# Sliding-window attention with a product-key expert layer on eight cores: first tile in another order, expert slots in groups of two

**Profiler page.** One profiled execution on the slowest core, in us unless ns is written; L12 is line 12 of the kernel. 1 busy time (PEld: TensorE's weight loads), 2 busy tenths in 40 slices (PEclk: granted clock), 3 DMA queues, 4 the chain that ended last, 5 costly groups with the idle time before them and its releaser, 6 DMA issues.

```text
span 3391.6 us, 39584 instructions; the slowest of 8 cores (3377.5 to 3391.6 us)
## 1 busy us (share of the span) xinstructions
PE 1711.9 (50%) x12016; PEld 953.5 (28%) x12016; DVE 1622.3 (48%) x3912; ACT 1851.8 (55%) x3375; POOL 1040.8 (31%) x1050
## 2 busy tenths in 40 slices
PE   6363654545455454645546455464554546455322
PEld 4332322223233232323223233232332223233100
DVE  3546354463544536345464544646345463544522
ACT  3274654747456474654746547474564646556333
POOL 1233332333323233333332333333332333333331
PEclk9676777677677676776667777666776767777555
DMA  9899999999999999999999999999999999999997
GB/s 176 135 171 170 173 169 173 169 172 170 169 174 169 172 169 169 174 169 173 169 171 172 169 173 169 175 170 168 174 169 174 169 172 172 169 171 169 171 170 134
DMA packets 158756, 573.69 MB, mean 169 GB/s; under 512 B 18000, under 2 KB 20048, under 8 KB 157264
## 3 DMA queue, kind: packets, MB, share of 16 engines
q0 software_dynamic: 150624, 550.57, 99.8%
q1 hardware_dynamic: 7920, 20.59, 1.8%
HBM read 1113.20 MB, written 8.39 MB: 331 GB/s over the span
## 4 chain that ended last, share of the span: by engine, by line
DMA 58%; PE 14%; DVE 13%; issue 9%; ACT 4%; POOL 2%; DVEq 1%; another core or an unknown queue 0%; POOLq 0%; ACTq 0%
DMA gb<-expd,fi 57%; PE psU L343 5%; DVE gb L669 3%; POOL gb L868 2%; PE psA L429 2%; DVE diag L683 2%; ACT gb L568 2%; PE psA L523 2%; PE psB L315 2%; DVE idx L793 1%; DVE val L789 1%; PE psA L315 1%; DMA wq<-wqd 1%; DVE pk L809 1%; DVEq L55 1%
## 5 line engine op out<-in xcount | busy, mean ns | idle before, releaser
L568 ACT ACTIVATE gb<-gb 128x1024 bf16<-128x1024 bf16 x1024 | 1081.1, 1056 | 1281.3 <-DVE gb L669 1180.4
L868 POOL DMA_INDIRECT gb<-expd,fi x1024 | 1028.5, 1004 | 2314.9 <-PE psU L343 2039.1
L669 DVE TENSOR_TENSOR gb<-gb,xn 128x1024 bf16<-128x1024 bf16 x1024 | 707.5, 692 | 1406.5 <-DMA gb<-expd,fi 1318.6
L343 PE MATMUL psU<-gb,diag 128*128 128x512 bf16 x2048 | 723.9, 517 | 680.6 <-DVE diag L683 679.5
L343 PEld LDWEIGHTS psU<-gb,diag 128*128 128x128 bf16 x2048 | 236.2, 123 | 1087.4 <-issue 1011.3
L492 PE MATMUL psT<-ident,att 128*128 128x128 bf16 x720 | 81.3, 269 | 240.4 <-ACT att L559 187.6
L683 DVE TENSOR_TENSOR diag<-ident,hw 128x512 bf16<-128x512 bf16 x256 | 177.2, 692 | 43.9 <-DVE hw L674 40.2
L568 ACT ACTIVATION_READ_ACCUMULATOR gb<-gb 128x1 f32 x1024 | 192.5, 188 | 0.0
L429 PE MATMUL psA<-qe,picks 128*128 128x448 bf16 (+1 forms) x256 | 87.6, 473 | 106.1 <-ACT qe L559 106.1
L492 PEld LDWEIGHTS psT<-ident,att 128*128 128x128 bf16 x720 | 60.5, 121 | 279.6 <-issue 278.4
L523 PE MATMUL psA<-wo,qT 128*128 128x512 bf16 x256 | 83.8, 488 | 101.5 <-ACT qT L559 101.5
(11 more groups left out here) (146 smaller groups left out, 2422.2 us busy)
## 6 DMA issues: line engine op xcount, KB each, us to landing
gb<-expd,fi POOLq DMA_INDIRECT x1024
xr<-xh SPq DMA_DIRECT2D x18, 512.0 KB, 11.2
out<-xr SPq DMA_DIRECT2D x16, 512.0 KB, 9.5
wp<-wpd POOLq DMA_DIRECT2D x4, 1024.0 KB, 78.5
wq<-wqd POOLq DMA_DIRECT2D x8, 256.0 KB, 17.9
wk<-wkd POOLq DMA_DIRECT2D x2, 1024.0 KB, 31.7
wv<-wvd POOLq DMA_DIRECT2D x2, 1024.0 KB, 44.7
wo<-wod POOLq DMA_DIRECT2D x2, 1024.0 KB, 56.7
```

Of the source, the lines that this page charges most:

```text
L343: m = e.matmul(psU[:, 512 * half:512 * (half + 1)], diag[:, 128 * (s % (2 * GS)):128 * (s % (2 * GS) + 1)], gb[:, 2048 * b + 1024 + 512 * ...
L568: e.activation(out=gd, in_=gd, func=AF.Copy, accum_out=hid[:, k:k + 1]).then_inc(*hid_ok.up((t, k)))
L669: e.tensor_tensor(out=gd, in0=gd, in1=xn[:, D * (t % 2):D * (t % 2 + 1)], op=AO.mult).then_inc(*dot_ok.up((t, k)))
L868: e.indirect_dma_start(out=gb[:, 2048 * b:2048 * (b + 1)], out_offset=None, in_=expd[:, :], in_offset=IndirectOffsetOnAxis(ap=fi[:, 64 * ( ...
```

**Timings so far.**

- time, median of 3: 3392.84 us (3388.29 to 3394.8)
- profiled execution: 3393.21 us, span 3391.6 us
- cores: 3377.5 to 3391.6 us
- busy: PE, PEld: 1711.9 us (50%), 953.5 us (28%)
- busy: VectorE, ScalarE, GpSimd: 1622.3 us (48%), 1851.8 us (55%), 1040.8 us (31%)
- DMA: 573.69 MB, mean 169 GB/s; software queue 550.57 MB, 99.8% of 16 engines
- chain that ended last: DMA 58%, PE 14%, DVE 13%, issue 9%, ACT 4%

**Task.**

```python
# x: (4, 4096, 1024)
x = x + attn(layernorm(x))          # 16 heads of 64, window of 256, causal,
                                    # relative position scores clipped at 64
h = layernorm(x)
xn = rmsnorm(h) * norm_w
q = xn @ w_q.T                      # 8 heads, 2 halves of 128
sim1, sim2 = q[..., 0, :] @ keys0.T, q[..., 1, :] @ keys1.T      # 256 keys each
s1, i1 = top_k(sim1, 8); s2, i2 = top_k(sim2, 8)
fs, pk = top_k(s1[..., :, None] + s2[..., None, :], 8)           # 64 sums -> 8
fi = take(i1 * 256 + i2, pk)                                     # 65536 experts
wd, wu = expert_down[fi], expert_up[fi]                          # 64 rows a token
hidden = gelu(einsum('btd,bthkd->bthk', xn, wd)) * relu(fs)
x = x + einsum('bthk,bthkd->btd', hidden, wu)
```

**Patch.** Two things are changed. Groups of slots have GS = 2 slots instead of 4, so gelu, hw, diag and the matmuls into psU come twice as often for half as many slots, and a gather buffer is freed by groups of two. The lists of the first tile are put in another order: attention's steps are interleaved otherwise, the output projection starts with the first four chunks (outA) before the second half of attention is done (outB), heads 0 and 1 of the expert choice are done one by one (lone, fl) with a semaphore count each, and the choice for heads 4 to 7 (top4 to fi3) moves from ahead of slot 0 to between slots 0 to 5. With that go: the weights wk in 4 pieces for each half, the second half of wq in one piece; x of the halo tiles and picks later in their queue; the mask, which is the same for tiles from the third on, loaded 3 times instead of 16; and xn computed with norm_w first and the scale last, the first of the two operations no longer waiting for the scale. Later tiles keep their tables.

```diff
-GS = 4
+GS = 2
...
-    maskd = dram_in("maskd", [NQT * 128, 384], BF16)
+    maskd = dram_in("maskd", [3 * 128, 384], BF16)
...
+    PE_1ST = [(n, 2) for n in ("xT", "Q0", "Q1", "qE", "sh0", "sh1")] + [
+        ("xT", 0), ("bi0", 2), ("xT", 1), ("bi1", 2), ("K3", 0), ("K3", 1), ("score", 0), ("K3", 2),
+        ("score", 1), ("K3", 3), ("ptr", 0), ("score", 2), ("K3", 4), ("ptr", 1), ("score", 3),
+        ("K3", 5), ("ptr", 2), ("score", 4), ("K3", 6), ("ptr", 3), ("score", 5), ("K3", 7),
+        ("V3", 0), ("ptr", 4), ("score", 6), ("V3", 1), ("ptr", 5), ("score", 7), ("V3", 2),
+        ("ptr", 6), ("av", 0), ("av", 1), ("av", 2), ("av", 3), ("ptr", 7), ("V3", 3), ("V3", 4),
+        ("aoT0", 2), ("V3", 5), ("outA", 2), ("av", 4), ("av", 5), ("av", 6), ("av", 7)] + [
+            (n, 2) for n in ("aoT1", "outB", "xnT", "P0", "sim0", "P1", "sim1", "P2", "P3", "sim2",
+                             "sim3")]
...
+                   (n, 2) for n in ("av1", "h1a", "h1b", "xn", "top0", "lone0", "fl0", "top1",
+                                    "lone1", "fl1", "top2", "top3", "best1", "fi1")]
+    DVE_EARLY = {0: ["top4"], 1: ["top5", "best2"], 2: ["fi2"], 3: ["top6"], 4: ["top7", "best3"],
+                 5: ["fi3"]}
...
         for q in range(NQT):
             for k in range(64):
                 yield "slot", q, k
+                if q == 0:
+                    for what in early.get(k, ()):
+                        yield what, 2, k
...
+            elif what in ("outA", "outB"):
+                z = "AB".index(what[3])
+                w.wait_ge(*aot_out.at((t, z)))
+                if z == 0:
+                    take("A")
+                for i in range(2):
+                    w.wait_ge(*wo_in[i].at("all"))
+                    for c in range(4 * z, 4 * z + 4):
+                        m = e.matmul(psA[:, 512 * i:512 * (i + 1)], qT[:, 128 * c:128 * (c + 1)],
+                                     wo[:, 4096 * i + 512 * c:4096 * i + 512 * (c + 1)],
+                                     start=(c == 0), stop=(c == 7))
...
+                done(e.scalar_tensor_tensor(out=tmp, in0=x, scalar=bna[:, 0:1], in1=normw[:, :],
+                                            op0=AO.subtract, op1=AO.mult))
                 w.wait_ge(*rstd_ok.at((t, 1)))
-                done(e.tensor_scalar(out=tmp, in0=x, scalar1=bna[:, 0:1], scalar2=rstd[:, 2:3],
-                                     op0=AO.subtract, op1=AO.mult))
-                e.tensor_tensor(out=xn[:, D * (t % 2):D * (t % 2 + 1)], in0=tmp,
-                                in1=normw[:, :], op=AO.mult).then_inc(*xn_ok.up(t))
+                e.tensor_scalar(out=xn[:, D * (t % 2):D * (t % 2 + 1)], in0=tmp,
+                                scalar1=rstd[:, 2:3], scalar2=None,
+                                op0=AO.mult).then_inc(*xn_ok.up(t))
...
-        for i in range(2):
-            for j in range(4):
-                o = 1024 * j
-                e.dma_start(out=wq[:, 4096 * i + o:4096 * i + o + 1024],
-                            in_=wqd[i][:, o:o + 1024]).then_inc(*wq_in[i].up("all", 16))
-        for wts, src, into in ((wk, wkd, wk_in), (wv, wvd, wv_in), (wo, wod, wo_in)):
+        for wts, src, into, runs in ((wq, wqd, wq_in, (4, 1)), (wk, wkd, wk_in, (4, 4)),
+                                     (wv, wvd, wv_in, (1, 1)), (wo, wod, wo_in, (1, 1))):
...
-                w.wait_ge(*fi_ok.at((q, s // 16)))
+                w.wait_ge(*fi_ok.at((q, "head", s // 8) if q == 0 and s < 16 else (q, s // 16)))
```

More of the change, by code:

```diff
@@ new lines, in build_core_program @@
+    ACT_1ST = [(n, 2) for n in ("warm", "rs0", "xT", "Qa", "Qb", "qE")] + [
+        ("rs0", 0), ("rs0", 1), ("sh", 2), ("xT", 0), ("xT", 1), ("bi", 2), ("K3", 0), ("exp", 0),
+        ("K3", 2), ("exp", 1), ("ptr", 0), ("exp", 2), ("K3", 4), ("ptr", 1), ("exp", 3),
+        ("ptr", 2), ("exp", 4), ("K3", 6), ("ptr", 3), ("exp", 5), ("ptr", 4), ("exp", 6),
+        ("ptr", 5), ("exp", 7), ("ptr", 6), ("ptr", 7)] + [
+            (n, 2) for n in ("aoT0", "aoT1", "rs1", "xnT", "Pa", "Pb", "P1")]
@@ new lines, in build_core_program @@
+    DVE_1ST = [("warm", 2), ("ln", 2), ("xln", 2), ("rel", 2), ("ln", 0), ("xln", 0), ("ln", 1),
+               ("xln", 1), ("bi", 2), ("K3", 1), ("max", 0), ("max", 1), ("K3", 3), ("max", 2),
+               ("max", 3), ("K3", 5), ("max", 4), ("max", 5), ("K3", 7), ("V3", 0), ("max", 6),
+               ("V3", 1), ("max", 7), ("V3", 2), ("av0", 2), ("V3", 3), ("V3", 4), ("V3", 5)] + [
+                   (n, 2) for n in ("av1", "h1a", "h1b", "xn", "top0", "lone0", "fl0", "top1",
+                                    "lone1", "fl1", "top2", "top3", "best1", "fi1")]
@@ L280, in sims_of, with work @@
         return ([psU, psB] if t == 2 else [psB, psA])[i % 2]
-    def work(table, first):
+    V3_BANK = ("U1", "V", "U0", "U1", "U0", "U1")
+    def work(table, first, early={}):
         for what, t in first:
@@ L385, in tensor @@
                 u, i = t % 3, t // 3
-                bank = ("V", "U0", "U1")[(t + 2) % 3]
+                bank = V3_BANK[t]
                 w.wait_ge(*wv_in[i].at("all"))
@@ L462, in tensor @@
                 w.wait_ge(*bias_b.at(t))
-                w.wait_ge(*mask_in[t % 2].at(t))
+                w.wait_ge(*mask_in[t == 3].at(min(t, 4)))
                 for sub in range(2):
@@ L480, in tensor @@
                     m = e.matmul(dst[:, 512 * sub:512 * sub + 384], ident[:, :],
-                                 mask[:, 384 * (t % 2):384 * (t % 2 + 1)],
+                                 mask[:, 384 * (t == 3):384 * ((t == 3) + 1)],
                                  start=False, stop=True)
@@ L515, in tensor @@
                 turn(xT, aot_out.at(t), aot_ok, t)
+            elif what in ("aoT0", "aoT1"):
+                i = int(what[3])
+                w.wait_ge(*av_out.at((t, i)))
+                take("T")
+                for c in range(4 * i, 4 * i + 4):
+                    m = e.transpose(out=psT[:, 128 * c:128 * (c + 1)],
+                                    in_=xT[:, 128 * c:128 * (c + 1)], identity=ident[:, :])
+                m.then_inc(*aot_ok.up((t, i)))
+                leave(aot_out.at((t, i)), "T")
+            elif what in ("outA", "outB"):
[9 more added lines that the diff above has]
+                                     start=(c == 0), stop=(c == 7))
+                    if z == 1:
+                        m.then_inc(*oproj_ok.up((t, i)))
+                if z == 1:
+                    leave(h1_ok.at(t), "A")
             elif what in ("out0", "out1"):
@@ L634, in scalar @@
                 lift(probt_of(t, hp), psT[:, 0:768], ptr_out, (t, hp))
+            elif what in ("Qa", "Qb"):
+                i = "ab".index(what[1])
+                w.wait_ge(*q_ok.at((t, i)))
+                lift(qT[:, 512 * i:512 * (i + 1)], psB[:, 512 * i:512 * (i + 1)], q_out,
+                     t if i else (t, 0), 0.125)
+            elif what in ("aoT0", "aoT1"):
+                i = int(what[3])
+                w.wait_ge(*aot_ok.at((t, i)))
+                lift(qT[:, 512 * i:512 * (i + 1)], psT[:, 512 * i:512 * (i + 1)], aot_out, (t, i))
             elif what == "aoT":
@@ L660, in stats @@
             done(e.bn_aggr(out=bna[:, :], in_=bns[:, :]))
-        for what, t, k in work(DVE_AT, DVE_1ST):
+        for what, t, k in work(DVE_AT, DVE_1ST, DVE_EARLY):
             if what == "slot":
@@ L710, in vector @@
                 e.tensor_copy(vR[:, D * u + 512 * i:D * u + 512 * (i + 1)],
-                              [psV[:, :], psU[:, 0:512], psU[:, 512:1024]][(t + 2) % 3]
+                              {"V": psV[:, :], "U0": psU[:, 0:512], "U1": psU[:, 512:1024]}[V3_BANK[t]]
                               ).then_inc(*v3_out.up(t))
@@ L796, in vector @@
                 w.wait_ge(*top_ok.now())
[L797 to L800, removed]
+            elif what[0:4] in ("best", "lone"):
+                n = 2 if what[0:4] == "best" else 1
+                h0 = n * int(what[4])
+                v4 = val[:, 16 * h0:16 * (h0 + n)].rearrange("p (h s a) -> p h s a", s=2, a=8)
+                e.tensor_copy(idf[:, 16 * h0:16 * (h0 + n)], idx[:, 16 * h0:16 * (h0 + n)])
                 done(e.tensor_tensor(
[L802 to L805, removed]
+                    out=pair[:, 0:64 * n].rearrange("p (h a b) -> p h a b", a=8, b=8),
+                    in0=v4[:, :, 0, :].unsqueeze(3).to_broadcast([128, n, 8, 8]),
+                    in1=v4[:, :, 1, :].unsqueeze(2).to_broadcast([128, n, 8, 8]), op=AO.add))
+                for h in range(n):
                     m = e.max(out=fs[:, 8 * h:8 * h + 8], in_=pair[:, 64 * h:64 * (h + 1)])
                 done(m)
-                for h in range(2):
+                for h in range(n):
                     m = e.max_index(out=pk[:, 8 * h:8 * h + 8], in_max=fs[:, 8 * h:8 * h + 8],
@@ L811, in vector @@
                 done(m)
-            elif what[0:2] == "fi":
-                i = int(what[2])
+            elif what[0:2] in ("fi", "fl"):
```

(74 more changed lines are left out.)

**Outcome.** Change in run time: -0.49%.

The changed kernel takes 3373.17 us (median of 20 executions), the kernel before 3391.09 us in the same comparison. The ratio is 0.9951, 95% interval 0.9939 to 0.9962, so 16.6 us less, between 13 and 21 us. The forecast was 3376 us within 3368 to 3388 us and faster by over 0.2%. The profiled execution took 3372.67 us with a span of 3371.1 us on core 7, against 3391.6 us before, 20.5 us less.

What follows compares the result with a forecast made beforehand. The prediction took the kernel as bound by its DMA engines; 12.5 us (holes) + 4 (masks) + 1.8 (tail) - 2 (allowance) gave about 16 us won, so 3376 us, 8 times in 10 between 3368 and 3388 us.

Steps and rivals of the forecast that it cites:

- time can be won only where the DMA engines idle or have fewer bytes: First tile to last gather: DMA share stays about 1.03, so only idle stretches or fewer bytes can win time.
- the first gather would come before 101 us: First tile: waiting for one head instead of two and projecting one block early brings the first gather before 101 us.
- 12 to 13 of 15.5 us of holes would be won: First tile, 100 to 110 and 140 to 160 us: idle DMA time of 15.5 us, 12 to 13 us won.
- the second hole comes from VectorE being kept from slot 0 by the choice for the last heads: First tile, 140 to 160 us: 12 buffers full, VectorE kept from slot 0; 2.4 and 4.5 us lost, nearly all won.
- The tail, 1.8 us forecast: After the last gather: matmuls of two slots instead of four, 3.58 us halved, 1.8 us less.
- The masks, 4 us forecast: Hardware DMA queue: thirteen mask loads of 98 KB go, 1.28 MB, about 4 us less.
- 120 more table loads at 154 us of ScalarE: ScalarE: 8 more table loads a tile, 120 in all at 1.28 us, 154 us.
- The 2 us allowed for them and for more instructions on the DMA engines: DMA engines: more instructions and table loads were allowed a cost of 2 us.
- ScalarE's lag could outlast the queued gathers: Attention stretches: 2 us idle DMA in each of 15 tiles, 14 us lost, 3407 us; slower by over 0.2%: chance 0.05.

**Why the prediction was right.**

The main cause: the kernel is bound by its DMA engines, which run at a share of 1.03 from the first tile to the last gather, and the change closed the holes of the first tile in which they idled, 12.4 us in the mean of the cores (15.8 us on the slowest) down to 0.6 us (0.7 us). Nearly all of that is the first hole, ahead of the first gather, which now comes at 98.5 us instead of 108.7 us in the mean of the cores. Some 2 us come from a shorter tail, and some 4 us fewer are spent by the DMA engines on mask loads.

A sum made from these three items alone can be held against all that was measured. The hole of each kernel is (1.03 - DMA share) x 72 us of the window from 98 to 170 us, the mean over its cores, from one profile; the tail counts -2.0 us with groups of two, the masks -3.7 us with 3 loads. The time is given twice, as the difference to the kernel before with its 95% interval: of the slowest core, from the ratio, and of the mean of the 8 cores' spans, from its scatter over the executions, which is smaller. For the whole change the second rests on a single execution of the kernel before (3384.4 us) and is good to some 4 us.

| kernel | hole, us | sum against before, us | slowest core, us | mean of the cores, us |
|---|---|---|---|---|
| before | 12.4 | | | |
| all of the change | 0.6 | -17.5 | -16.6 (-21 to -13) | -17.3 |
| groups of two alone | 12.1 | -2.3 | -3.7 (-7 to -1) | -2.4 (-3.6 to -1.2) |
| change with groups of four | 4.5 | -11.6 | -14.2 (-19 to -9) | -14.0 (-15.2 to -12.7) |
| change with the late heads' choice ahead of slot 0 | 5.4 | -12.7 | -14.2 (-19 to -9) | -13.4 (-14.9 to -12.0) |
| change with 16 mask loads | 1.2 | -13.2 | -14.9 (-20 to -10) | -12.4 (-13.4 to -11.3) |
| change with a delay on VectorE ahead of the first gather | 13.9 | -4.2 | -3.7 (-7 to -1) | -4.5 (-5.6 to -3.3) |
| attention lists, the new loads and 3 masks alone | 8.1 | -8.0 | -6.8 (-10 to -4) | -9.5 (-11.4 to -7.7) |

Each sum lies in the interval of the slowest core and in that of the mean, but for the mean of the change with groups of four, and none is off by more than 2.6 us. Two pairs show the exchange rate. The delay adds 13.3 us of idle DMA time to the changed kernel, and the kernel takes 12.9 us more, between 8 and 18 us. The change with 16 mask loads and the groups of two alone have the same groups and the same masks, and were timed side by side: they differ by 10.9 us of hole, and by 10.0 us in the mean of the cores (8.8 to 11.2 us).

Point by point:

- That time can be won only where the DMA engines idle or have fewer bytes: held. With groups of two alone the stretch from 160 us to the end moved 171 GB/s at a share of 1.03, the same as before.
- That the first gather would come before 101 us: held, 98.1 us instead of 107.9 us on the slowest cores. In the mean of the cores it came at 102.9 us with the attention lists and new loads alone, 98.5 us with choosing for one head at a time added, and 108.7 us before. The engines ran from the last weights into the first gathers at a share of 1.00.
- That 12 to 13 of 15.5 us of holes would be won: near in size, 15.1 us between the two slowest cores and 11.8 us in the mean of the cores, but partly by luck in how it is made up. The forecast read both holes from the slowest core, 8.6 us ahead of the first gather and 6.9 us behind the first 12 gathers. In the mean of the cores the first was larger, 11.3 us, and the second was 1.2 us, because five of the eight cores had none. The two errors nearly cancel.
- That the second hole comes from VectorE being kept from slot 0 by the choice for the last heads, and goes because slot 0 starts before that choice: half of the mechanism, and the step that was missed. The 12 buffers hold about 38 us of gathers (12 x 3.17 us), so the 13th gather must follow the first within 38 us. Before, it did by a hair on the cores that ran through (37.9 to 38.2 us, no hole). On the three others VectorE stood still or slowed for some us (the section on the hardware has more) and it came after 40.7 to 43.6 us: there were the holes. What the order and the groups of two do is to make room for such a stop. The table below shows that each gives a part of the room and that only both together hold on every core. The prediction credited groups of two with the tail alone.

| kernel | 13th gather after the first, undisturbed cores, us | cores with an engine standing still, us | second hole on these, us |
|---|---|---|---|
| before | 37.9 to 38.2 | 40.7 to 43.6 | 0.9 to 6.8 |
| groups of two alone | 31.8 to 32.0 | 34.5 to 40.1 | 0 to 2.3 |
| change with groups of four | 34.8 | 41.7 to 43.8 | 2.3 to 6.3 |
| change with the late heads' choice ahead of slot 0 | 36.8 to 36.9 | 44.6 to 45.5 | 4.9 to 7.2 |
| all of the change | 25.2 to 26.0 | 32.0 to 33.4 | 0 |

- The tail, 1.8 us forecast: 2.0 us, of which the matmuls give 1.7 us and the smaller diag 0.26 us.
- The masks, 4 us forecast: 3.7 us by the share of their queue, which is rounded to 3.4 us. The changed kernel with 16 loads took 1.7 us more on the slowest core, with an interval that holds 0 and 3.7 us. The mean of the cores says more: with the hole and the tail taken off, what is left of the gain is 3.5 to 6.1 us in the five kernels with 3 loads, and 0.1 and -0.8 us in the two with 16. By this the masks do cost time, some 4 us; the size is rough, as each hole comes from one profile.
- 120 more table loads at 154 us of ScalarE: the count and the sum are exact (150 and 120 loads instead of 90 and 60). The 2 us allowed for them and for more instructions on the DMA engines were not found: the two instruction queues have 0.2% and 0.1% of the span before and after. Without this allowance the forecast would have been 3374 us. Part of the fit of the total is luck for this reason too.
- That ScalarE's lag could outlast the queued gathers, the way to the other side: it did not. ScalarE is busy 9.70 of 10 us in an attention stretch (1620 to 1630 us), with a DMA share of 1.01 in the same window.

Of the table loads the Trainium skill, "ScalarE: Activation LUTs", section "What ACT_TABLE_LOAD costs", says about 1283 ns for the load and a drain of some 1380 ns, 2.66 us for each switch. The load agrees to the nanosecond. The drain does not show: ahead of the 150 loads for gelu ScalarE was idle for 19.6 us in all, 0.13 us each, and ahead of the 512 gelus for 55.8 us, 0.11 us each. An estimate by the page's figure is 319 us of ScalarE for the 120 added switches; ScalarE's busy time rose by 194 us, 154 us of it in loads.

What stays open: on the slowest core the three kernels that differ from the changed one in one part (groups, place of the choice, masks) lie within 0.8 us of one another and 1.7 to 2.4 us above it in ratio, while the sums would say 4.3 to 5.9 us; the intervals, 4 to 5 us to either side, allow both. The holes are read from one execution each, and which cores have an engine standing still differs from kernel to kernel; why it does was not tried.

**What to carry to other kernels.**

When the transfer engines are busy from a first point to a last one, put the effort into the two ends: list the windows in which their share falls, find what releases the next transfer in each, and expect about one microsecond of time for each one closed, even at the price of extra work on engines with time to spare (194 us of ScalarE here). Read these windows on every core: here the slowest one showed a hole of 6.9 us that five of eight cores did not have. For a ring of buffers look at when the first buffer comes back, not only at when the first slot starts: the size of a group and the work placed between slots act together there, and the time to spare decides whether a stop of some us makes a hole. A delay put in on purpose is a cheap way to show the exchange rate when the single parts are too small to time, and the mean of the cores' spans is a finer measure than the slowest core.

**What the runs showed of the hardware.**

ScalarE and VectorE stood still in the first tile on some cores and not on others, with the same program. ScalarE's timeline of core 6, in the kernel with the change and groups of four; "remote" is the profile's name for a releaser that it does not find on this core:

```profile
94.62 0.60 ACT L587 ACTIVATE att<-psB 128x512 bf16<-128x512 f32 x1 [2.74 <-PE psB L319]
117.23 1.02 ACT L587 ACTIVATE att<-psA 128x1024 bf16<-128x1024 f32 x1 [22.01 <-remote]
```

The matmuls it copies from had ended by about 105 us, so it stood for some 12 us more, while the gathers filled the DMA queue. In the kernels with the new order the 13th gather comes 7 to 10 us later on the cores on which ScalarE stood still than on the undisturbed ones of the same kernel; in the kernel before, where VectorE did, 3 to 6 us later. On core 0 of the same execution the same copy ran at 103.57 us, the 13th gather was issued at 134.84 us instead of 141.66 us, and the first tile had 2.2 us of idle DMA time instead of 8.6 us. In the changed kernel the copy ran at 114.88 us on core 0 and at 107.51 us on core 7, and neither had a hole of more than 0.7 us: the new order has room for the stall. In both kernels one transfer of an instruction queue (q14) ran between 108 and 112 us on the stalled cores, but on the cores without such a stall too. What the engine waited for was not tried and stays open.

The clock that TensorE was granted was lower with groups of two: 0.686 to 0.694 of full speed in the profiled execution of the changed kernel against 0.704 to 0.712 before, and 0.704 to 0.713 with groups of four put back. That is a mean of stretches at the two levels, 1.2 and 2.4 GHz. No cost of it shows. In the profiled execution with the choice ahead of slot 0 four cores had 0.630 to 0.636 and spans of 3352 to 3364 us, the four others 0.689 to 0.691 and 3365 to 3369 us.
